# Row numbers kept per tile, pair weights in the gathered rows, and all pair loads of the last stage begun together

## The edit

The row numbers get one buffer per tile, and the wait for an old scatter ahead of them is gone. The router writes the pair weights into column `D + 1` of the scattered rows; each tile copies that column to `wsl`, and ScalarE evicts each quarter of the result with it as the scale. The load of a tile's rows and that of its weights wait for different things. In the last stage a partition takes eight neighbouring rows of the result (4 KB in one piece), all eight loads are issued at once from SyncE's and ScalarE's queues into `yb` and the freed weight buffer, VectorE alone adds the pairs in one instruction per block, and the residual add reads and writes with a stride of four to put the columns in order. The declarations of the tiles are left out here.

```diff
@@ -192,6 +192,24 @@

         def mixer_done(ins):
             ins.then_inc(sem("mixer"), 1)
+
+        def pairs(b):
+            if b < NX:
+                return yb[:, b, :]
+            n = TB * TOPK * D
+            return wbuf[:].rearrange("p s c -> p (s c)")[:, (b - NX) * n:(b - NX + 1) * n]
+
+        def pair_rows(b):
+            rows = ybuf[DUMMY + TOPK * BW * b:DUMMY + TOPK * BW * (b + 1), :]
+            return rows.rearrange("(p r) d -> p (r d)", p=P)
+
+        def pairs_in(b):
+            if b < RING:
+                return f"raw_in{b}", 16 * (2 * NB * NU // RING + 1)
+            if b < RING + NX:
+                s = b - RING
+                return f"xr_in{s}", 16 * ((NTILE + NX - 1 - s) // NX + 1)
+            return "wbuf_in0", 16 * ((NTILE + NX - 1) // NX + 1)

         block = ctx.enter_context(nc.Block())
@@ -383,15 +401,20 @@

             store_weights(E - 1)

-            def load_tile(i):
+            def load_rows(i):
+                s = i % NX
+                if i >= NX:
+                    sp.wait_ge(sem("xt_ps"), i - NX + 1)
+                    sp.wait_ge(sem("idx_ok"), i - NX + 1)
+                at = sp.value_load(tbl[0:1, 1, i:i + 1], min_val=0, max_val=SPARE)
+                sp.dma_start(xr[:, s].rearrange("p r c -> p (r c)"),
+                             xg[bass.ds(at, SL), :].rearrange("(p r) c -> p (r c)", p=P)).then_inc(sem(f"xr_in{s}"), 16)
+
+            def load_weights(i):
                 s = i % NX
                 if i >= NX:
                     sp.wait_ge(sem("y_ok"), i - NX + 1)
-                    sp.wait_ge(sem("idx_ok"), i - NX + 1)
                 e = sp.value_load(tbl[0:1, 0, i:i + 1], min_val=0, max_val=E - 1)
-                at = sp.value_load(tbl[0:1, 1, i:i + 1], min_val=0, max_val=SPARE)
-                sp.dma_start(xr[:, s].rearrange("p r c -> p (r c)"),
-                             xg[bass.ds(at, SL), :].rearrange("(p r) c -> p (r c)", p=P)).then_inc(sem(f"xr_in{s}"), 16)
                 sp.dma_start(wbuf[:, s, :], wt[e]).then_inc(sem(f"wbuf_in{s}"), 16)

             sp.wait_ge(sem("unit_used"), 2 * NU * NB)
@@ -399,14 +422,8 @@
             sp.wait_ge(sem("slot_ok"), NB + 1)
             sp.wait_ge(sem("xg_scat"), 16 * TOPK * TB * NB)
             for i in range(NTILE):
-                load_tile(i)
-
-            def load_pairs(b):
-                if b >= NX:
-                    sp.wait_ge(sem("z_ok"), b - NX + 1)
-                rows = ybuf[DUMMY + TOPK * BW * b:DUMMY + TOPK * BW * (b + 1), :]
-                sp.dma_start(yb[:, b % NX].rearrange("p q c d -> p q (c d)"),
-                             rows.rearrange("(q p c) d -> p q (c d)", p=P, c=TOPK)).then_inc(sem(f"xr_in{b % NX}"), 16)
+                load_rows(i)
+                load_weights(i)

             def store_block(b):
                 sp.wait_ge(sem("o_ok"), b + 1)
@@ -414,12 +431,10 @@

             for c in range(2):
                 sp.wait_ge(sem(f"y_scat{c}"), 16 * SQ * ((NTILE + 1 - c) // 2))
-            for b in range(NX):
-                load_pairs(b)
+            for b in range(0, NB, 2):
+                sp.dma_start(pairs(b), pair_rows(b)).then_inc(sem(pairs_in(b)[0]), 16)
             for b in range(NB):
                 store_block(b)
-                if b + NX < NB:
-                    load_pairs(b + NX)
             for c in range(2):
                 sp.wait_ge(sem(f"out_done{c}"), 16 * (NB // 2))
@@ -1025,9 +1040,13 @@

             def rows_out(i):
                 act.wait_ge(sem("yo_ps"), i + 1)
+                act.wait_ge(sem("idx_ok"), i + 1)
                 if i >= 2:
                     act.wait_ge(sem(f"y_scat{i % 2}"), 16 * SQ * (i // 2))
-                nc.scalar.activation(yo[:, i % 2].rearrange("p r d -> p (r d)"), ps[:, 7, :], ACT.Copy).then_inc(sem("yo_ok"), 1)
+                for r in range(SQ):
+                    last = nc.scalar.activation(yo[:, i % 2, r, :], ps[:, 7, r * P:(r + 1) * P], ACT.Copy,
+                                                scale=wsl[:, i, r:r + 1])
+                last.then_inc(sem("yo_ok"), 1)

             act.wait_ge(sem("unit_used"), 2 * NU * NB)
             round_in(0)
@@ -1047,14 +1066,10 @@
             biased(NTILE - 1)
             rows_out(NTILE - 1)

-            for b in range(NB):
-                act.wait_ge(sem(f"xr_in{b % NX}"), 16 * ((NTILE + NX - 1 - b % NX) // NX + b // NX + 1))
-                if b >= 2:
-                    act.wait_ge(sem("zt_ps"), b - 1)
-                for q in range(TB):
-                    last = nc.scalar.activation(zb[:, b % 2, q, :], yb[:, b % NX, q, 0, :], ACT.Copy,
-                                                scale=wts[:, TB * b + q, 0:1])
-                last.then_inc(sem("z0_ok"), 1)
+            for c in range(2):
+                act.wait_ge(sem(f"y_scat{c}"), 16 * SQ * ((NTILE + 1 - c) // 2))
+            for b in range(1, NB, 2):
+                act.dma_start(pairs(b), pair_rows(b)).then_inc(sem(pairs_in(b)[0]), 16)


         @block.vector
@@ -1450,11 +1465,12 @@
                     own_step(dve, b, "router", RO, 14)
                     nc.vector.reciprocal(rq[:], rq[:]).then_inc(sem("router_own"), 1)
                     own_step(dve, b, "router", RO, 15)
-                    nc.vector.tensor_tensor(wts[:, bass.ts(b, TB), :].rearrange("p t c -> p c t"), w2[:],
+                    nc.vector.tensor_tensor(xs[:, :, :, D + 1], w2[:],
                                             rq[:].unsqueeze(1).to_broadcast([P, TOPK, TB]), ALU.mult).then_inc(sem("w_ok"), 1)
                 if slot == 15:

                     dve.wait_ge(sem("pos_ps"), b + 1)
+                    dve.wait_ge(sem("w_ok"), b + 1)
                     nc.vector.tensor_tensor(sl0[:], ps[:, 6, P:P + TB * E].rearrange("p (q e) -> p q e", e=E),
                                             ebase[:].unsqueeze(1).to_broadcast([P, TB, E]), ALU.add).then_inc(sem("router_own"), 1)
                     nc.vector.tensor_reduce(mred[:], sel[:].rearrange("p q e -> p e q"), AX, ALU.add).then_inc(sem("router_own"), 1)
@@ -1549,9 +1565,8 @@
             def rest_in(i):
                 s = i % NX
                 dve.wait_ge(sem(f"xr_in{s}"), 16 * (i // NX + 1))
-                if i >= NX:
-                    dve.wait_ge(sem(f"y_scat{(i - NX) % 2}"), 16 * SQ * ((i - NX) // 2 + 1))
-                nc.vector.tensor_tensor(idx[:, s, :], xr[:, s, :, D].bitcast(I32), dmy[:, i, :], ALU.max).then_inc(sem("idx_ok"), 1)
+                nc.vector.tensor_copy(wsl[:, i, :], xr[:, s, :, D + 1])
+                nc.vector.tensor_tensor(idx[:, i, :], xr[:, s, :, D].bitcast(I32), dmy[:, i, :], ALU.max).then_inc(sem("idx_ok"), 1)
                 dve.wait_ge(sem("xh_ok"), i + 1)
                 nc.vector.tensor_tensor(xl[:, i % 2, :], ps[:, 6, :], xh[:, i % 2, :].bitcast(F32), ALU.subtract)\
                     .then_inc(sem("xl_ok"), 1)
@@ -1577,20 +1592,22 @@
                     rest_in(i + 2)

             def total(b):
-                dve.wait_ge(sem("z0_ok"), b + 1)
-                for q in range(TB):
-                    last = nc.vector.scalar_tensor_tensor(zb[:, b % 2, q, :], yb[:, b % NX, q, 1, :], wts[:, TB * b + q, 1:2],
-                                                          zb[:, b % 2, q, :], ALU.mult, ALU.add)
-                last.then_inc(sem("z_ok"), 1)
+                dve.wait_ge(sem(pairs_in(b)[0]), pairs_in(b)[1])
+                if b >= 2:
+                    dve.wait_ge(sem("zt_ps"), b - 1)
+                y = pairs(b).rearrange("p (q c d) -> p q c d", q=TB, c=TOPK)
+                nc.vector.tensor_tensor(zb[:, b % 2], y[:, :, 0, :], y[:, :, 1, :], ALU.add).then_inc(sem("z_ok"), 1)

             def finish_block(b):
                 dve.wait_ge(sem("zt_ps"), b + 1)
                 if b >= 2:
                     dve.wait_ge(sem(f"out_done{b % 2}"), 16 * (b // 2))
-                nc.vector.tensor_tensor(ot[:, b % 2, :], ps[:, b % 2, :], res[:, b * BW:(b + 1) * BW], ALU.add).then_inc(sem("o_ok"), 1)
+                nc.vector.tensor_tensor(ot[:, b % 2, :].rearrange("d (p q) -> d q p", q=TB),
+                                        ps[:, b % 2, :].rearrange("d (q p) -> d q p", q=TB),
+                                        res[:, b * BW:(b + 1) * BW].rearrange("d (p q) -> d q p", q=TB), ALU.add)\
+                    .then_inc(sem("o_ok"), 1)

             dve.wait_ge(sem("res3_ok"), NB)
-            dve.wait_ge(sem("w_ok"), NB)
             total(0)
             for b in range(1, NB):
                 total(b)
@@ -1717,7 +1734,7 @@
                 pool.wait_ge(sem("idx_ok"), i + 1)
                 for r in range(SQ):
                     nc.gpsimd.indirect_dma_start(
-                        out=ybuf, out_offset=bass.IndirectOffsetOnAxis(ap=idx[:, i % NX, r:r + 1].bitcast(U32), axis=0),
+                        out=ybuf, out_offset=bass.IndirectOffsetOnAxis(ap=idx[:, i, r:r + 1].bitcast(U32), axis=0),
```

(9 more changed lines are left out.)

## The computation

```python
logits = xt @ Wr + br
probs = jax.nn.softmax(logits, axis=-1)
top_p, top_idx = jax.lax.top_k(probs, TOP_K)          # TOP_K = 2
weights = top_p / top_p.sum(axis=-1, keepdims=True)
...
h = jax.nn.gelu(jnp.einsum('end,edh->enh', xe, W1) + b1[:, None, :], approximate=False)
y = jnp.einsum('enh,ehd->end', h, W2) + b2[:, None, :]
...
out = (weights[:, :, None] * sel).sum(axis=1)          # sel: the two rows of y of a token
x = x + out
```

## The kernel as it stood

| what | value |
|---|---|
| median of three runs | 1372.5 us (1370.27 to 1374.85) |
| profiled execution, its own time / its span | 1370.91 us / 1369.1 us |
| busy: PE / DVE / ACT / POOL | 81% / 59% / 45% / 41% of the span |
| mean granted TensorE clock | 0.898 of full speed |
| first scatter of the expert stage / start of the last tile's scatter | 1108.92 us / 1328.96 us |
| scatter issue on POOL (L1719) | 92 times, mean 1012 ns; most 0.96 us, 0.30 us apart; 1.48 us at 1320.52 us |
| result eviction on ACT (L1030) | 0.60 us per tile |
| weights of a tile, issue to landing | 1028 KB, 5.0 us |
| pairs of a block, issue to landing | 512 KB, 4.0 us |
| one block's weighted sum: ACT / DVE | 1.28 us / 1.14 us |
| one block's residual add on DVE | 0.68 us |

### Profiler output for the unedited kernel

One profiled execution on the slowest core, in us unless ns is written; L12 is line 12 of the kernel. 1 busy time (PEld: TensorE's weight loads), 2 busy tenths in 40 slices (PEclk: granted clock), 3 DMA queues, 4 the chain that ended last, 5 costly groups with the idle time before them and its releaser, 6 DMA issues.

```text
span 1369.1 us, 17018 instructions
## 1 busy us (share of the span) xinstructions
PE 1115.5 (81%) x4803; PEld 854.6 (62%) x4803; DVE 804.4 (59%) x1875; ACT 616.9 (45%) x1097; POOL 558.9 (41%) x467
## 2 busy tenths in 40 slices
PE   5999788888888774989999999999997187677862
PEld 4777566666666562568768677686865165555641
DVE  4999787777776526553547365463744354445434
ACT  3888655555555311354444443343432054434432
POOL 1778545566655420222242443334343224333450
PEclk9999999999999875899999999999999589988885
DMA  7910576566666420147455554545541244434425
GB/s 266 425 54 0 169 246 201 197 214 218 211 199 205 155 76 0 62 154 246 153 186 167 186 196 162 194 163 189 188 165 47 92 166 150 145 138 175 146 74 184
DMA packets 69021, 224.77 MB, mean 164 GB/s; under 512 B 12177, under 2 KB 17969, under 8 KB 62706
## 3 DMA queue, kind: packets, MB, share of 16 engines
q1 hardware_dynamic: 63986, 213.92, 45.5%
q0 software_dynamic: 4992, 10.36, 2.2%
HBM read 185.80 MB, written 38.45 MB: 164 GB/s over the span
## 4 chain that ended last, share of the span: by engine, by line
PE 34%; issue 23%; DVE 18%; POOL 18%; ACT 3%; DMA 3%; SPq 0%; DVEq 0%; POOLq 0%; ACTq 0%
PE ps L240 8%; PE ps L242 8%; PE ps L241 8%; POOL scratch_y L1719 7%; POOL t_al L229 4%; POOL scratch_slots L1695 4%; DVE t_al L229 2%; DVE t_acc L1144 2%; POOL t_lg L1628 2%; PE ps L531 2%; PE ps L621 1%; ACT t_ah L221 1%; DVE t_acc L1141 1%; DVE t_rt L1417 1%; DMA t_yb<-scratch_y 1%
## 5 line engine op out<-in xcount | busy, mean ns | idle before, releaser
L229 DVE TENSOR_TENSOR t_al<-t_raw,t_ah 128x1024 fp32r<-128x1024 f32 x192 | 265.8, 1392 | 195.7 <-ACT t_ah L221 195.4
L221 ACT ACTIVATE t_ah<-t_raw 128x1024 fp32r<-128x1024 f32 x256 | 267.9, 1055 | 238.7 <-PE ps L242 193.9
L229 POOL TENSOR_TENSOR t_al<-t_raw,t_ah 128x1024 fp32r<-128x1024 f32 x64 | 163.0, 2546 | 311.3 <-ACT t_ah L221 311.2
L1719 POOL DMA_INDIRECT scratch_y<-t_yo,t_idx x92 | 93.1, 1012 | 156.8 <-ACT t_yo L1030 135.4
L240 PE MATMUL ps<-t_ah,t_x2h 128*128 128x512 f32 x256 | 115.3, 451 | 21.4 <-POOL t_al L229 18.2
L240 PE MATMUL ps<-t_ah,t_x0h 128*128 128x512 f32 x256 | 122.3, 478 | 10.3 <-DVE t_al L229 6.0
L241 PE MATMUL ps<-t_al,t_x0h 128*128 128x512 f32 x256 | 105.4, 412 | 0.0
L242 PE MATMUL ps<-t_ah,t_x0l 128*128 128x512 f32 x256 | 104.7, 409 | 0.0
L1695 POOL DMA_INDIRECT scratch_slots<-t_xs,t_sli x64 | 65.7, 1027 | 95.0 <-DVE t_sli L1471 77.9
L242 PE MATMUL ps<-t_ah,t_x2l 128*128 128x512 f32 x256 | 102.3, 400 | 0.0
L240 PE MATMUL ps<-t_ah,t_xnh 128*128 128x512 f32 x256 | 102.2, 399 | 0.0
(11 more groups left out here) (328 smaller groups left out, 2472.0 us busy)
## 6 DMA issues: line engine op xcount, KB each, us to landing
t_raw<-in_adjt SPq DMA_DIRECT2D x256, 512.0 KB, 3.8
t_wbuf<-scratch_weights SPq DMA_DIRECT2D x23, 1028.0 KB, 5.0
scratch_slots<-t_zi SPq DMA_DIRECT2D x16, 1056.0 KB, 25.2
scratch_weights<-t_wst SPq DMA_DIRECT2D x8, 1028.0 KB, 6.0
t_xr<-scratch_slots SPq DMA_DIRECT2D x23, 264.0 KB, 2.8
t_yb<-scratch_y SPq DMA_DIRECT2D x8, 512.0 KB, 4.0
t_hin<-in_hin SPq DMA_DIRECT2D x1, 2336.0 KB
t_res<-in_xt SPq DMA_DIRECT2D x1, 2048.0 KB, 17.9
```

The source lines that it names most:

```text
L221: nc.scalar.activation(ah[:, s, :], raw[:, s, :], ACT.Copy).then_inc(sem("rounded"), 1)
L229: which.tensor_tensor(al[:, s, :], raw[:, s, :], ah[:, s, :].bitcast(F32), ALU.subtract).then_inc(lo_sem(u), 1)
L1719: nc.gpsimd.indirect_dma_start(out=ybuf, out_offset=bass.IndirectOffsetOnAxis(ap=idx[:, i % NX, r:r + 1].bitcast(U32), axis=0), in_=yo[:, ...
```

## On the chip

Faster: a run takes 6.3% less time than it did.

The changed kernel takes 1286.07 us (median, 1284.39 to 1286.69), the kernel before 1373.45 us in the same comparison; the ratio is 0.9365, with a 95% interval of 0.9345 to 0.9385. The profiled execution of the changed kernel took 1286.5 us and its span is 1284.7 us, against 1369.1 us.

What follows compares the result with a forecast made beforehand. VectorE's wait for old scatters was taken to bound the expert stage; removing it gives 64 us and the last stage 14 us, 78 us together, less 2 us for fuller DMA queues: 1296 us, range 1276 to 1322.

Steps and rivals of the forecast that it cites:

- The wait goes, and TensorE bounds the tile: Expert stage: per-tile row numbers remove 5.26 us of waiting in a 10.27 us tile, leaving TensorE's own 6.4 us.
- GpSimd might need up to 7 us a tile, so 7.1 us a tile: Expert stage: four scatters need about 5.1 us, up to 7 us beside VectorE's copies; tile taken as 7.1 us.
- 64 us were forecast: Expert stage: 22 tiles, averaging 10.0 us before, give back 2.9 us each, about 64 us.
- strongest counter-case: Expert stage: scatters beside copies take over 2.6 us, GpSimd over 10.3 us a tile; about 1385 us; slower: chance 0.02.
- The weights carried in the rows are off the path: Expert stage: the weight column adds a small copy per tile, claimed to be off the path.
- The last stage saves 14 us: Last stage: beginning all loads at once on two queues cuts 34 us to some 20 us, saving about 14 us.
- The pace of 1.6 us per block: Last stage: transfer and VectorE's 0.7 us sum and 0.7 us residual set about 1.6 us a block, against 3.5 us.
- the sum of 20 us: Last stage: 4 us for the first block, 7 x 1.6, then 5 us for last sum, transpose and store.
- 2 us back for the fuller DMA queues: Whole kernel: 2 us of the 78 us gain held back for fuller DMA queues.

## Looking back

### Why the prediction was right, and which of its terms were off

The main cause of the measured gain, 1373.45 to 1286.07 us, is the expert stage: its tiles took 226.1 us and take 147.1 us. VectorE waited 109.2 us for old scatters before it could write the row numbers into a shared buffer, and TensorE waited 50.9 us for VectorE. With the row numbers kept per tile and nothing else changed, the kernel took 1317.32 us. With the row loads also issued earlier it took 1293.6 us. With the wait put back into the changed kernel it took 1389.05 us.

**The wait goes, and TensorE bounds the tile.** Right. The prediction had a tile of 10.27 us with 5.26 us of waiting, and TensorE's own work at 6.4 us. Tiles are now 6.45 to 6.48 us apart, but for one of 7.54 us, and TensorE is busy for 21.00 us of a window of 21 us. The tile became 3.8 us shorter and not 5.3 us, because TensorE worked through queued products during a part of the wait. In the tile of the kernel before from which the prediction took its 10.27 us, TensorE stood idle for 2.0 us, its first matmuls after that began about 0.43 us apart, and from 1287.6 us on they began 0.23 us apart:

```profile
1283.89 0.51 PE L240 MATMUL ps<-t_xh,t_wbuf 128*128 128x512 f32 x1 [2.00 <-DVE t_xl L1556]
...
1284.20 0.62 PE L241 MATMUL ps<-t_xl,t_wbuf 128*128 128x512 f32 x1
...
1284.62 0.63 PE L242 MATMUL ps<-t_xh,t_wbuf 128*128 128x512 f32 x1
...
1288.75 0.40 PE L241 MATMUL ps<-t_gelo,t_wbuf 128*128 128x512 f32 x1
...
1288.99 0.40 PE L242 MATMUL ps<-t_geh,t_wbuf 128*128 128x512 f32 x1
```

That is the lower clock level (1.2 GHz) and then the higher one (2.4 GHz); the window from 1276 to 1297 us reads 0.83. The idle time and the slow start, 3.2 us at half pace, or 1.6 us lost, add up to 3.6 us. This is the account of that tile: earlier in the stage the windows read 0.92 with more idle time.

**GpSimd might need up to 7 us a tile, so 7.1 us a tile.** This is the step that was mis-sized. The prediction took one scatter of 1.48 us beside a copy as a sign that all might be slowed. In the changed kernel the mean of the 92 scatter issues fell from 1012 to 966 ns, and one that started together with a copy took 0.96 us, so GpSimd needs about 5.1 us of the 6.47 us. The worry was not empty: with only the row numbers and row loads changed, at the same pace, the mean was 1082 ns and 62 of the 92 took over 1.0 us. But that makes 5.5 us a tile, still below TensorE's 6.47 us. Why the two kernels differ in this was not tried. From first scatter to first pair load the tiles gave back 79.0 us where 64 us were forecast. The prediction's strongest counter-case, in which each scatter takes 2.6 us and GpSimd sets a pace slower than before, is nowhere near.

**What the prediction left out: the row loads.** It gave the whole gain to the wait. With the wait gone alone, or in the changed kernel with the row load waiting again for an evicted result, a tile takes about 7.4 us on average. With the wait gone alone the rows go out about 2.8 us before TensorE turns them and take 2.7 us to land; TensorE has by then waited for them, up to 1.0 us a tile and 14.0 us from 1112 to 1250 us. With the late row load in the changed kernel it waits for rows in some tiles only, up to 0.8 us there, and the rest of the loss lies in short waits ahead of its products. The late load costs 19 to 24 us in all (1305.07 against 1286.07 us, and 1317.32 against 1293.6 us). Issued earlier, 7.6 us before they are turned, the rows take longer to land (4.8 us) and nobody waits. Before, at 10.3 us a tile, the late issue cost nothing (in such a tile the rows went out 5.5 us before TensorE turned them): it was a second limit behind the first.

**The weights carried in the rows are off the path.** Right. In the kernel with only the row numbers and row loads changed, which has neither them nor the quarter evictions (1.14 us rather than 0.60 us a tile), the tiles are 6.45 to 6.48 us apart as with them.

**The last stage saves 14 us.** Too large: it took 34.1 us and takes 26.3 us. The pace of 1.6 us per block was right wherever VectorE could run. What failed is that the sum of 20 us had no term for a wait on a store. The first store, issued at 1266.09 us, stands behind the pair loads, which move 390 to 450 GB/s until about 1270 us; VectorE waits 4.83 us for it, as there are only two output buffers. With a buffer for each block the last stage took 21.4 us and the kernel 1281.35 us, which is close to the forecast of 20 us. The Trainium skill, in "DMA: Bandwidth & Descriptors", section "Queues, rings and completion order", says that on each DMA engine descriptors are consumed in ring order; stores and half of the loads come from SyncE's queue, and the trace agrees: the first store takes 6.9 us to land where the median of the eight is 2.0 us. That row does not tell the order in the queue from the plain load on the DMA engines, as half of the loads came from ScalarE's queue. And the gain that is left is mostly not that of beginning all loads at once: with three loads ahead as before, and the rest of the change kept, the last stage took 28.9 us and the kernel 1287.07 us.

**2 us back for the fuller DMA queues.** The first scatter came 2.3 us later, so the size fits, but that is luck as far as the runs show: over the traces of the eight kernels the first scatter lies anywhere from 1108.9 to 1115.6 us, 1110.8 us with the row numbers alone, and its reason wasn't tested.

The errors partly cancel, which is luck too: 15 us too little for the tiles, 6 us too much for the last stage, and 1286 us instead of 1296 us.

### What to carry to other kernels

Look for an engine that waits to overwrite something small, such as a table of indices, until a slow consumer is through: here 23 buffers of four numbers per partition in place of three are worth 56 us. When such a wait goes, check every load against the new pace, from its issue to its first reader, for the next limit may lie just behind: here a load issued about 2.8 us ahead of its use, and as long in landing, cost 19 to 24 us. And where many loads are begun at once, see what stands behind them in the same queue, and give the stores enough buffers that nobody waits for the first one.

### What the runs showed of the hardware

- A scatter lands later when a large load is issued close to it. In the changed kernel with the wait put back, the wait behind the last scatter of a tile ended 4.8 to 5.9 us after that scatter's start in the seven tiles in which a 1 MB load went out within 0.6 us of it, and 2.3 to 2.8 us after it in the 13 others. In the kernel before, a load of 264 KB of rows went out 0.6 to 0.7 us after it in six tiles, and the wait ended after 2.9 to 3.9 us; in the 14 others after 2.3 to 2.5 us.
- VectorE's residual add of 128x512 with a stride of four elements on its output and its residual operand in SBUF takes 1.05 to 1.10 us against 0.68 us without the stride. The Trainium skill, in "SBUF — State Buffer", section "Door 1: The DMA port swizzle", says that accesses that cross to a new 16-byte line pay a penalty, and four fp32 values are 16 bytes. The rows agree with it, but no run here changed the stride alone.
- ScalarE's quarter evictions of 128x128 with a scale per partition take 1.14 us for four, against 0.60 us for one of 128x512.
- TensorE's granted clock was 1.00 in every window of the expert stage in which it was busy without a gap, and also in the kernel with the row numbers alone, where it waited up to 1.0 us a tile and was busy for 36.1 to 37.6 us of 42. In the kernel before, it was 0.91 to 0.92 from 1108 to 1191 us and 0.80 to 0.87 from there to 1335 us, and the higher values do not go with less idle time: 0.92 with TensorE busy for 14.03 us of 21, 0.83 with 17.02 us of 21.
